# Four staging buffers for the expert weights, and their low halves made on VectorE

## The chip, the cores and the metric

The kernel runs on one core of a Trainium2 chip. The metric is device time in microseconds (us) of one execution; the times given are medians of several executions.

## The reference

The input x is (16, 256, 16, 16): 16 batches, 256 channels n, and 16 x 16 values (f, t) per channel. Two blocks are added to x, each behind a layer norm of its own:

```
x = x + conv(ln_c(x))                  # ASTGCN-like block, per batch
t = tokens(x)                          # 16 * 256 = 4096 tokens of 256 values
t = t + moe(ln_t(t))                   # 8 experts, the best 2 of each token

conv:  E = softmax(V_e @ sigmoid(prod + b_e))        # temporal attention
       S = softmax(V_s @ sigmoid(prod2 + b_s))       # spatial attention, 256 x 256 per batch
       out = sum_k  (cheb[k] * S)^T x Theta[k]       # graph convolution, k < 3
       y = relu(rw x + rb + conv1d(relu(out), tw) + tb);  layer norm over f of y
moe:   h = gelu(x w1[e] + b1[e]);  out = h w2[e] + b2[e]     # 256 -> 1024 -> 256
       layer norm of (x + out), gamma, beta, weighted by the gate
```

The expert weights, 8 x (256 x 1024 + 1024 x 256) float32 values, are used as two bfloat16 halves, a high one (the rounded value) and a low one (the rest), so that three bfloat16 products stand for one float32 product.

## The kernel before

The kernel has three stages. An opening (to some 60 us) normalises x over its channels and makes the temporal attention of all batches. The convolution stage (some 60 to 410 us) takes one batch per step. The expert stage (some 410 us to the end) goes over 39 tiles of 256 rows that were sorted by expert.

The convolution stage is a pipeline written out by hand. Every engine runs a function `step(f, q)` for f = -1 to 17; in it work of four batches stands side by side: a = f + 1 (spatial attention, first half), f (softmax, graph convolution), k = f - 1 (the 1d convolution, layer norm over f, new x) and d = f - 2 (token norm, router). On VectorE and, in the changed kernel, on GpSimd there is also g = f - 3 (placing of the rows). Each engine runs its instructions in the order in which they are written, and waits on semaphores that other engines raise. So a step of TensorE is a fixed list: the logits of f (L393), z of f (L381), the 1d convolution of k (L402 to L404), transposes of f (L412), the mean of k (L421), the transposes of d (L430), two products of a (L438, L457), the router of d (L447), the variance of k (L467), the graph convolution of f (L474), and near its end the transposes of `rep` for k (L487), which wait for VectorE.

`rep` is the inverse square root of the variance of k. VectorE makes it after L467 has brought the variance: `invert` has 13 links (L853, then Newton steps at L693 to L701, then the copy at L857), between them a drain each, and woven in between are the links of `choose`, the two best experts of batch d (L835 to L848). Then VectorE scales and adds (L891, L893) with the result of L487, and goes on to the next step: the maximum of the logits (L909), the softmax's scaling (L926, for which L412 waits), the token norm (L933), the centred y (L938), three products with `cheb` (L943), the copy of the router's logits (L947), the addition to prod2 (L950).

Beside this the weights of the experts are split. 64 chunks of 128 x 512 float32 values are loaded by SP's queue (L289), four per step, into two staging buffers. ScalarE makes the high half of a chunk (`split_hi`, L593) at four places spread over its step, GpSimd the low half (`split_lo`, L1102: staged value minus high half, to bfloat16) as soon as the high half is there. The load of a chunk waits until the low half of the chunk two before it is done. GpSimd's step is: four `split_lo` of f, then `stage_qq` (a small copy for batch a + 1, L1091), then the power that gives the token norm's 1/sigma of k (L1123), which waits for VectorE's next step, then four indirect DMAs that scatter the rows of d to the buffer `xbuf` in HBM (L1129).

Of the kernel before, what the change touches and what calls it, by code (L numbers as in the profile page):

```python
# [28 lines left out]
U32 = mybir.dt.uint32  # L29
ALU = mybir.AluOpType  # L30
# [4 lines left out]
B = 16  # L35
# [5 lines left out]
E = 8  # L41
# [6 lines left out]
WCH = 8  # L48
# [26 lines left out]
def metaformer_kernel(nc, xin, pack, wall, ebc, out):  # L75
    with ExitStack() as ctx:
# [42 lines left out]
        xn = [carve(512).rearrange("p (h n) -> p h n", h=2) for _ in range(2)]  # L119
        stage = [carve(512) for _ in range(2)]  # L120
        z = carve(2 * KC * 2 * P).rearrange("p (n h k c) -> p n h k c", n=2, h=2, k=KC)
# [11 lines left out]
        triB, onesB = carve(P // 2, BF16), carve(P // 2, BF16)  # L133
        small = carve(560)
        at = [0]

        def tiny(n, dt=F32):
            v = small[:, at[0]:at[0] + n]
            at[0] += n
            assert at[0] <= 560  # L140
            return v if dt == F32 else v.bitcast(dt)
# [61 lines left out]
        s_pack, s_xa = sem("pack_in"), [sem(f"xall_in{g}") for g in range(4)]  # L203
        s_wst = [sem(f"wstage_in{j}") for j in range(2)]
        s_setup, s_half = sem("conv_constants"), sem("pool_constants")
# [68 lines left out]
        def _(sp):  # L274
# [8 lines left out]
            def step(f, q):  # L283
                a, f, k, d = batches(f)
                if f is not None:
                    for j in range(4):
                        if not first(f) or j >= 2:
                            sp.wait_ge(s_wlo, 4 * f + j - 1)
                        sp.dma_start(stage[j % 2], wall[bass.ds(4 * f + j, 1)].rearrange("a p c -> p (a c)")).then_inc(  # L289
                            s_wst[j % 2], 16)  # L290
                if k is not None:
                    if not first(k):
                        sp.wait_ge(s_x1s, 16 * k)
                    sp.wait_ge(s_x1, k + 1)
                    sp.dma_start(out[bass.ds(k * N, N), :].rearrange("(h p) n -> p h n", p=P),
                                 xall[:, bass.ds(k, 1)].rearrange("p b h n -> p (b h) n")).then_inc(s_x1s, 16)
# [267 lines left out]
        def _(act):  # L564
# [25 lines left out]
            def split_hi(f, j):  # L590

                act.wait_ge(s_wst[j % 2], 16 * (2 * f + j // 2 + 1))
                act.activation(whi_f[:, bass.ds((4 * f + j) * 512, 512)], stage[j % 2], ACT.Copy).then_inc(s_whi, 1)  # L593

# [4 lines left out]
            def step(f, q):  # L599
# [19 lines left out]
                if d is not None:  # L619
                    act.wait_ge(s_tt, d + 1)  # L620
                    act.activation(tnT.rearrange("p d k -> p (d k)"), bank[1][:], ACT.Copy).then_inc(s_ttc, 1)
                if f is not None:
                    split_hi(f, 0)
                if a is not None:
# [8 lines left out]
                if f is not None:  # L633
                    z_copy(f, 1, 0)
                    z_copy(f, 1, 1)
                    split_hi(f, 1)
                if a is not None:
                    act.wait_ge(s_t1, a + 1)
                    act.activation(sig, sig, ACT.Tanh, scale=0.5).then_inc(s_th, 1)
                if f is not None:  # L640
                    split_hi(f, 2)
                if d is not None:
                    act.activation(rows[q][:, :, 1, 0:N], rows[q][:, :, 0, 0:N], ACT.Copy).then_inc(s_r1c, 1)
                if f is not None:
                    split_hi(f, 3)
                if d is not None:
                    act.wait_ge(s_gd, d + 1)
                    act.activation(ge, gd, ACT.Exp).then_inc(s_ge, 1)

            steps(act.Fori, step)  # L650
# [36 lines left out]
        def _(dve):  # L687
# [196 lines left out]
            def finish_x1(n, k):  # L884
# [15 lines left out]
                elif n == 4:  # L900
                    ts(vv2, mv2[:, :, 1], 1e-5, None, ALU.add).then_inc(s_mv, 1)  # L901

            def step(f, q):
                g = f - 3 if not isinstance(f, int) or f >= 3 else None
# [23 lines left out]
                if d is not None:  # L928
# [6 lines left out]
                    last.then_inc(s_tn, 1)  # L935
                if k is not None:
                    dve.wait_ge(s_mean, k + 1)
                    tt(cen, y, bank[6][:, 0:N].unsqueeze(1).broadcast_to([P, 2, N]), ALU.subtract).then_inc(s_cen, 1)  # L938
# [6 lines left out]
                if d is not None:  # L945
                    dve.wait_ge(s_rl, d + 1)
                    dve.tensor_copy(lg, bank[7][:, 2 * C:2 * C + 2 * E].rearrange("p (h e) -> p h e", h=2)).then_inc(s_lgc, 1)  # L947
                if a is not None:
                    dve.wait_ge(s_pr, a + 1)
                    tt(sig, bank[1][:], const("bs"), ALU.add).then_inc(s_t1, 1)  # L950
# [112 lines left out]
        def _(pool):  # L1063
# [12 lines left out]
            wlo_f = wlo_x[:, 0:E * WCH * 512]  # L1076
            whi_f = whi[:].rearrange("p e c -> p (e c)")


# [17 lines left out]

            def split_lo(f, j):

                pool.wait_ge(s_whi, 4 * f + j + 1)  # L1100
                at = bass.ds((4 * f + j) * 512, 512)
                pool.tensor_tensor(wlo_f[:, at], stage[j % 2], whi_f[:, at], ALU.subtract).then_inc(s_wlo, 1)  # L1102

            def step(f, q):
                a, f, k, d = batches(f)
                if f is not None:
                    if not first(f, 3):
                        pool.wait_ge(s_x1s, 16 * (f - 2))
                    split_lo(f, 0)
                    split_lo(f, 1)  # L1110
                if f is not None:
                    split_lo(f, 2)
                    split_lo(f, 3)
                if a is not None:
                    if not first(a):
                        pool.wait_ge(s_lr, a)
                    stage_qq(a + 1, q)
                if d is not None:
                    pool.wait_ge(s_r1c, d + 1)
                    pool.wait_ge(s_sc, 64 * d + 32)  # L1120
                if k is not None:
                    pool.wait_ge(s_mv, k + 1)
                    pool.tensor_tensor(rsd2, vv2, mhalf, ALU.pow).then_inc(s_pw, 1)  # L1123
                if d is not None:
                    pool.wait_ge(s_half, POOL_SET)
                    pool.wait_ge(s_ix, d + 1)
                    for h in range(2):
                        for s in range(2):
                            pool.indirect_dma_start(out=xbuf, out_offset=bass.IndirectOffsetOnAxis(idx[q][:, h, s:s + 1].bitcast(U32), 0),  # L1129
                                                    in_=rows[q][:, h, s, :], in_offset=None).then_inc(s_sc, 16)  # L1130

            steps(pool.Fori, step)


# [74 lines left out]
```

## Time and profile before

| | |
|---|---|
| median of 3 runs | 894.05 us (892.89 to 895.04) |
| profiled execution | 892.67 us, span 890.9 us, mean granted TensorE clock 0.956 |
| TensorE matmul busy | 774.4 us, 87% of the span |
| TensorE weight load busy | 638.7 us |
| VectorE busy | 586.9 us |
| ScalarE busy | 438.8 us |
| GpSimd busy | 394.6 us |
| GpSimd L1102 (`split_lo`) | 64 times, 74.3 us |
| ScalarE L593 (`split_hi`) | 64 times, 40.0 us |
| chain that ended last | PE 51%, DVE 17%, DMA 12%, issue 10%, POOL 4% |

PE is TensorE, PEld its weight load, DVE VectorE, ACT ScalarE, POOL GpSimd, SP SyncE; L12 is line 12 of the kernel. A busy share is an average over the three stages. What a change inside the convolution stage does is read from one of its steps: where TensorE stands still there, and what ended that wait. In the timelines the columns are the start from the span's start, the busy time in us, the engine, the line and operation, output and input, the count, and in brackets the engine's idle time before it and what ended it. The time of a group of merged instructions is from the first start to the last end.

### The profile page before, as it was taken

The page shows a single profiled execution, that of the slowest core. Times are in us where ns is not written, and L with a number is a line of the kernel's source. Part 1 is how long each engine was busy: PE and PEld are TensorE (multiplying, and loading weights), DVE is VectorE, ACT ScalarE, POOL GpSimd, SP SyncE. Part 2 cuts the span into 40 slices and gives each one's busy share as a digit, 9 for nine tenths or more (in the row PEclk, how much of TensorE's full clock was granted, in tenths as well). Part 3 has the DMA queues.
Part 4 walks back from the last instruction along what each step waited for, and adds up shares of the span by engine and source line. Part 5 has one row for each costly group of instructions (what it writes and reads, how often), then busy time and mean ns, then how long its engine had stood idle before and what let it go on. Part 6 is the DMA issues. An engine that isn't in the chain of part 4 may idle for free.

```text
span 890.9 us, 20514 instructions
## 1 busy us (share of the span) xinstructions
PE 774.4 (87%) x5469; PEld 638.7 (72%) x5470; DVE 586.9 (66%) x1852; ACT 438.8 (49%) x1063; POOL 394.6 (44%) x384
## 2 busy tenths in 40 slices
PE   1869998999999999741899999999999999999992
PEld 1636766777776777631788888888888888888881
DVE  6933677777776777753466667676666666666663
ACT  2416544445555555311655555555555555555550
POOL 5202344444545444423145444544455555445453
PEclk9869999999999999965899999999999999999996
DMA  9002222223222222215422222223322222332222
GB/s 328 1 1 60 71 84 84 83 94 107 89 89 95 94 93 85 84 47 177 158 33 46 46 44 46 47 47 47 47 47 47 39 44 47 47 47 47 48 38 24
DMA packets 45499, 62.52 MB, mean 70 GB/s; under 512 B 4448, under 2 KB 34912, under 8 KB 45216
## 3 DMA queue, kind: packets, MB, share of 16 engines
q1 hardware_dynamic: 29984, 42.11, 15.4%
q0 software_dynamic: 14400, 19.02, 12.9%
q10 hardware_dynamic: 1088, 1.07, 0.4%
q8 instruction: 12, 0.20, 0.1%
q14 instruction: 15, 0.12, 0.0%
HBM read 36.58 MB, written 25.60 MB: 70 GB/s over the span
## 4 chain that ended last, share of the span: by engine, by line
PE 51%; DVE 17%; DMA 12%; issue 10%; POOL 4%; DVEq 3%; POOLq 1%; SPq 1%; ACT 1%; ACTq 0%
PE bank L556 15%; PE bank L539 8%; DMA o<-wlo_x,work 6%; PE bank L381 5%; DMA work<-xbuf 4%; PE bank L393 3%; DVE work L701 2%; DVE work L697 2%; PE bank L457 2%; PE bank L438 2%; PE bank L447 2%; PE bank L467 2%; DVEq L957 2%; PE bank L513 2%; DVE work L734 2%
## 5 line engine op out<-in xcount | busy, mean ns | idle before, releaser
L678 ACT ACTIVATE work<-bank,cst 128x256 f32<-128x256 f32 x312 | 152.4, 488 | 183.9 <-PE bank L539 165.8
L556 PE MATMUL bank<-whi,work 128*128 x1248 | 206.7, 273 | 9.0 <-issue 7.2
L539 PE MATMUL bank<-wlo_x,whi 128*128 128x256 bf16 x1248 | 208.2, 274 | 0.0
L1156 POOL DMA_INDIRECT o<-wlo_x,work x78 | 134.1, 1719 | 113.5 <-DVE wlo_x L1057 98.3
L539 PE MATMUL bank<-wlo_x 128*128 128x256 bf16 x624 | 170.9, 274 | 0.0
L556 PE MATMUL bank<-wlo_x,work 128*128 x624 | 170.1, 273 | 0.0
L1028 DVE TENSOR_TENSOR work<-work 128x512 bf16<-128x512 f32 x156 | 105.2, 694 | 80.2 <-ACT work L679 80.2
L679 ACT ACTIVATE work<-bank,cst 128x256 bf16<-128x256 f32 x312 | 153.8, 493 | 0.0
L556 PEld LDWEIGHTS bank<-whi,work 128*128 128x128 bf16 x1248 | 119.2, 98 | 29.1 <-issue 15.0
L539 PEld LDWEIGHTS bank<-wlo_x,whi 128*128 x1248 | 122.8, 98 | 14.7
L1102 POOL TENSOR_TENSOR wlo_x<-work,whi 128x512 f32 (+1 forms) x64 | 74.3, 1162 | 80.9 <-ACT whi L593 80.6
L1145 POOL TENSOR_TENSOR work<-work 128x512 f32<-128x512 f32 x39 | 49.5, 1269 | 106.8 <-DMA o<-wlo_x,work 88.6
L474 PE MATMUL bank<-work 128*128 128x256 f32 x384 | 90.4, 386 | 0.0
L474 PEld LDWEIGHTS bank<-work 128*128 128x128 f32 x384 | 70.5, 190 | 8.6 <-issue 0.3
L1129 POOL DMA_INDIRECT xbuf<-work x64 | 63.2, 988 | 21.2 <-issue 15.0
L539 PEld LDWEIGHTS bank<-wlo_x 128*128 x624 | 61.4, 98 | 7.4
L556 PEld LDWEIGHTS bank<-wlo_x,work 128*128 128x128 bf16 x624 | 61.1, 98 | 7.1
L1123 POOL TENSOR_TENSOR work<-work 128x2 f32<-128x2 f32 x16 | 12.7, 797 | 106.0 <-DVE work L901 106.0
L593 ACT ACTIVATE whi<-work 128x512 f32 (+1 forms) x64 | 40.0, 625 | 29.8 <-DMA work<-wall 29.8
L1040 DVE TENSOR_TENSOR work<-work,bank 128x256 f32<-128x256 f32 x78 | 32.8, 421 | 28.1 <-PE bank L556 26.1
L381 PE MATMUL bank<-work 128*128 128x384 f32 x128 | 50.7, 499 | 0.0
L1152 POOL TENSOR_TENSOR work<-work,mvh 128x2 f32<-128x2 f32 x39 | 34.5, 885 | 24.8 <-DVE work L1046 22.3
(186 smaller groups left out, 1184.7 us busy)
## 6 DMA issues: line engine op xcount, KB each, us to landing
work<-wall SPq DMA_DIRECT2D x64, 256.0 KB, 2.7
work<-xbuf SPq DMA_DIRECT2D x39, 260.0 KB, 2.7
wlo_x<-xin SPq DMA_DIRECT2D x4, 1024.0 KB, 11.5
o<-wlo_x SPq DMA_DIRECT2D x16, 256.0 KB, 2.2
work<-ebc SPq DMA_DIRECT2D x1, 3072.0 KB, 12.5
cst<-pack SPq DMA_DIRECT2D x1, 2033.0 KB, 13.3
o<-wlo_x,work POOLq DMA_INDIRECT x78, 3.9
xbuf<-pad ACTq DMA_DIRECT2D x4, 260.0 KB, 3.7
```

The source lines that it names most:

```text
L381: pe.matmul(bank[2 + h][:, 0:KC * P], xn[q][:, h, nt * P:(nt + 1) * P], thB, start=True, stop=True).then_inc(s_z, 1)
L474: last = pe.matmul(bank[4][:, h * N:(h + 1) * N], z[:, n % 2, h, n // 2, :], am[:, n // 2, n % 2, :], start=(n == 0), stop=(n == 2 * KC - 1))
L539: last = pe.matmul(hp, wt[:, col:col + P], xt[q][:, d, :], start=(n == 0), stop=(n == 5))
L556: last = pe.matmul(bank[6 + a][:, 0:N], ht[p][:, c, a * P:(a + 1) * P], wt[:, col:col + N], start=(n == 0), stop=(n == 3 * FC - 1))
L593: act.activation(whi_f[:, bass.ds((4 * f + j) * 512, 512)], stage[j % 2], ACT.Copy).then_inc(s_whi, 1)
L678: act.activation(hf[j % 2][:, c % 2, :], hp, ACT.Gelu, bias=b)
L679: last = act.activation(hhi[q][:, c, :], hp, ACT.Gelu, bias=b)
L1028: tt(hlo[q][:, 2 * j:2 * j + 2, :], hf[j % 2], hhi[q][:, 2 * j:2 * j + 2, :], ALU.subtract).then_inc(s_lo, 1)
L1102: pool.tensor_tensor(wlo_f[:, at], stage[j % 2], whi_f[:, at], ALU.subtract).then_inc(s_wlo, 1)
L1129: pool.indirect_dma_start(out=xbuf, out_offset=bass.IndirectOffsetOnAxis(idx[q][:, h, s:s + 1].bitcast(U32), 0), in_=rows[q][:, h, s, :], ...
L1145: pool.tensor_tensor(r0[q], xrow[q][:, :, 0:N], gbb[:, 2, bass.ds(e, 1), :].broadcast_to([P, 2, N]), ALU.add)
L1156: pool.indirect_dma_start(out=out, out_offset=bass.IndirectOffsetOnAxis(gi[1 - q][:, a, 1:2].bitcast(U32), 0), in_=yo[:, a, :], in_offset= ...
```

## The change

Four staging buffers stand in place of two, each with a semaphore of its own. Two of them are those of before, one is new in the work area (in which `small` shrinks), and one is the first 512 columns of the constants, which hold u1 and u2 of the opening; its first load waits for the opening's product that reads u2 (`s_lh`). The load of chunk j of step f waits for `split_lo` of chunk j of step f - 1. ScalarE makes its four high halves behind everything else of its step. VectorE makes the low halves of the chunks of batch k = f - 1, so one step later: one between the token norm (L933) and the centred y (L938), three between the copy of the router's logits (L947) and the addition to prod2 (L950). GpSimd has none left; its power comes first in its step (for d, the same batch at the same time as before), then `stage_qq`, and then the scatter of g = f - 3, so that the last scatter stands behind the loop.

```
-        stage = [carve(512) for _ in range(2)]
+        stage = [carve(512), carve(512), cst[:, 0:512], carve(512)]
...
-        s_wst = [sem(f"wstage_in{j}") for j in range(2)]
+        s_wst = [sem(f"wstage_in{j}") for j in range(4)]
...   SP
                     for j in range(4):
-                        if not first(f) or j >= 2:
-                            sp.wait_ge(s_wlo, 4 * f + j - 1)
-                        sp.dma_start(stage[j % 2], wall[bass.ds(4 * f + j, 1)].rearrange("a p c -> p (a c)")).then_inc(
-                            s_wst[j % 2], 16)
+                        if not first(f):
+                            sp.wait_ge(s_wlo, 4 * f + j - 3)
+                        elif j == 2:
+                            sp.wait_ge(s_lh, 1)
+                        sp.dma_start(stage[j], wall[bass.ds(4 * f + j, 1)].rearrange("a p c -> p (a c)")).then_inc(
+                            s_wst[j], 16)
...   ScalarE: split_hi(f, 0) to split_hi(f, 3) taken from their four places, and at the end of step
+                if f is not None:
+                    for j in range(4):
+                        split_hi(f, j)
...   VectorE
+            def split_lo(f, j):
+
+                dve.wait_ge(s_whi, 4 * f + j + 1)
+                at = bass.ds((4 * f + j) * 512, 512)
+                tt(wlo_f[:, at], stage[j], whi_f[:, at], ALU.subtract).then_inc(s_wlo, 1)
...
                 if k is not None:
+                    if not first(k, 3):
+                        dve.wait_ge(s_x1s, 16 * (k - 2))
+                    split_lo(k, 0)
                     dve.wait_ge(s_mean, k + 1)
...
+                if k is not None:
+                    for j in range(1, 4):
+                        split_lo(k, j)
                 if a is not None:
                     dve.wait_ge(s_pr, a + 1)
...   GpSimd
+            def scatter(g, p):
+                pool.wait_ge(s_half, POOL_SET)
+                pool.wait_ge(s_ix, g + 1)
+                for h in range(2):
+                    for s in range(2):
+                        pool.indirect_dma_start(out=xbuf, ...).then_inc(s_sc, 16)
             def step(f, q):
+                g = f - 3 if not isinstance(f, int) or f >= 3 else None
                 a, f, k, d = batches(f)
-                if f is not None:
-                    if not first(f, 3):
-                        pool.wait_ge(s_x1s, 16 * (f - 2))
-                    split_lo(f, 0)
-                    split_lo(f, 1)
-                if f is not None:
-                    split_lo(f, 2)
-                    split_lo(f, 3)
+                if d is not None:
+                    pool.wait_ge(s_mv, d + 1)
+                    pool.tensor_tensor(rsd2, vv2, mhalf, ALU.pow).then_inc(s_pw, 1)
+                if g is not None:
+                    pool.wait_ge(s_r1c, g + 1)
+                    pool.wait_ge(s_sc, 64 * g + 32)
                 if a is not None:
                     if not first(a):
                         pool.wait_ge(s_lr, a)
                     stage_qq(a + 1, q)
...
+                if g is not None:
+                    scatter(g, 1 - q)
 
             steps(pool.Fori, step)
+            pool.wait_ge(s_r1c, B)
+            pool.wait_ge(s_sc, 64 * (B - 1) + 32)
+            scatter(B - 1, (B - 1) % 2)
```

## Rows read from the trace of the kernel before

**Rows 1.** Stretches: length, busy time of each engine, granted clock, DMA share, GB/s

```profile
237.45:257.73 20.28, 18.82 (x93) 14.36 (x93) 14.84 (x61) 10.47 (x23) 9.57 (x10) 1.00 0.29 91
500.00:600.00 100.00, 97.62 (x882) 85.92 (x881) 69.20 (x161) 55.94 (x146) 49.01 (x44) 1.00 0.29 47
```

**Rows 2.** Waits of TensorE, 60 to 400 us: total us, times, longest

```profile
PE bank L487 <- DVE work L857: 26.6, 16, 4.5
PE bank L412 <- DVE work L926: 1.6, 2, 1.4
```

**Rows 3.** Timeline, TensorE, three of the sixteen L487

```profile
94.58 0.44 PE L487 MATMUL bank<-cst,work 128*128 128x128 f32 x2 [0.52 <-DVE work L857]
...
256.72 0.44 PE L487 MATMUL bank<-cst,work 128*128 128x128 f32 x2 [1.46 <-DVE work L857]
...
378.10 0.44 PE L487 MATMUL bank<-cst,work 128*128 128x128 f32 x2 [2.59 <-DVE work L857]
```

**Rows 4.** Timeline, VectorE, from the variance to `rep` in one step

```profile
250.46 0.19 DVE L853 TENSOR_SCALAR work<-bank 128x32 f32<-128x32 f32 x1 [0.30 <-PE bank L467]
...
252.71 1.12 DVE L848 TENSOR_TENSOR work<-work 128x8 bf16<-128x8 bf16 x1
...
254.73 1.04 DVE L697 TENSOR_TENSOR work<-work 128x32 f32<-128x32 f32 x1
...
256.37 0.29 DVE L857 COPY work<-work 128x256 f32<-128x256 f32 x1
```

**Rows 5.** Timeline, VectorE, L853 of the steps f = 15 and 16, L857 of 16

```profile
370.68 0.19 DVE L853 TENSOR_SCALAR work<-bank 128x32 f32<-128x32 f32 x1 [1.81 <-PE bank L467]
...
391.25 0.19 DVE L853 TENSOR_SCALAR work<-bank 128x32 f32<-128x32 f32 x1 [1.67 <-PE bank L467]
...
395.36 0.29 DVE L857 COPY work<-work 128x256 f32<-128x256 f32 x1
```

**Rows 6.** Timeline, GpSimd, the last two `split_lo` of that step

```profile
252.65 1.16 POOL L1102 TENSOR_TENSOR wlo_x<-work,whi 128x512 f32 x1 [1.80 <-ACT whi L593]
254.57 1.15 POOL L1102 TENSOR_TENSOR wlo_x<-work,whi 128x512 f32 x1 [0.76 <-ACT whi L593]
```

**Rows 7.** Groups of VectorE, expert stage: count | busy us, mean ns

```profile
L1028 DVE TENSOR_TENSOR work<-work 128x512 bf16<-128x512 f32 x156 | 105.2, 694 | 80.2 <-ACT work L679 80.2
```

**Rows 8.** Timeline, VectorE, where the four low halves are to go

```profile
244.59 0.69 DVE L938 TENSOR_TENSOR work<-work,bank 128x512 f32<-128x512 f32 x1 [0.60 <-PE bank L421]
245.19 1.88 DVE L943 TENSOR_TENSOR work<-bank,cst 128x512 f32<-128x512 f32 x3
...
249.46 0.69 DVE L950 TENSOR_TENSOR work<-bank,cst 128x512 f32<-128x512 f32 x1 [2.27 <-PE bank L457]
```

**Rows 9.** Timeline, ScalarE, end of that step and start of the next

```profile
253.75 0.63 ACT L593 ACTIVATE whi<-work 128x512 f32 x1 [0.77 <-DMA work<-wall]
...
257.77 0.60 ACT L604 ACTIVATE work<-bank 128x512 f32<-128x512 f32 x1 [3.29 <-PE bank L474]
```

**Rows 10.** Line 289, the loads of the chunks

```profile
DMA to landing us min/median/max: 2.4/2.7/7.4
```

**Rows 11.** Timeline, GpSimd, first and last of the step's four scatters

```profile
242.84 1.06 POOL L1129 DMA_INDIRECT xbuf<-work  x1
...
246.74 0.96 POOL L1129 DMA_INDIRECT xbuf<-work  x1 [0.30 <-issue]
```

**Rows 12.** Timeline, TensorE, the product that `stage_qq` waits for

```profile
244.92 1.06 PE L438 MATMUL bank<-work 128*48 128x256 f32 x4
```

**Rows 13.** Timeline, all engines, behind the steps: two-input work beside a scatter

```profile
412.88 0.96 POOL L1129 DMA_INDIRECT xbuf<-work  x1 [0.31 <-issue]
413.37 0.48 DVE L1000 TENSOR_TENSOR work<-work,tcn 128x312 f32<-128x312 f32 x1
```

**Rows 14.** Stretch at the end of step 15

```profile
379.00:381.00 2.00, 1.31 (x4) 1.03 (x4) 1.83 (x11) 0.60 (x1) 0.00 (x0) 0.52 0.00 0
```

**Rows 15.** Chain that ended last: start, us, what; 1d convolution of step 16

```profile
383.57 0.85 PE bank L403 x2
```

More of the change, by code:

```diff
@@ L133, in metaformer_kernel @@
         triB, onesB = carve(P // 2, BF16), carve(P // 2, BF16)
-        small = carve(560)
+        small = carve(336)
         at = [0]
@@ L139, in tiny @@
             at[0] += n
-            assert at[0] <= 560
+            assert at[0] <= 336
             return v if dt == F32 else v.bitcast(dt)
@@ L590, in split_hi @@
             def split_hi(f, j):
-                act.wait_ge(s_wst[j % 2], 16 * (2 * f + j // 2 + 1))
-                act.activation(whi_f[:, bass.ds((4 * f + j) * 512, 512)], stage[j % 2], ACT.Copy).then_inc(s_whi, 1)
+                act.wait_ge(s_wst[j], 16 * (f + 1))
+                act.activation(whi_f[:, bass.ds((4 * f + j) * 512, 512)], stage[j], ACT.Copy).then_inc(s_whi, 1)
             def z_copy(f, nt, h):
@@ L621, in step @@
                     act.activation(tnT.rearrange("p d k -> p (d k)"), bank[1][:], ACT.Copy).then_inc(s_ttc, 1)
-                if f is not None:
-                    split_hi(f, 0)
                 if a is not None:
@@ L635, in step @@
                     z_copy(f, 1, 1)
-                    split_hi(f, 1)
                 if a is not None:
@@ L639, in step @@
                     act.activation(sig, sig, ACT.Tanh, scale=0.5).then_inc(s_th, 1)
-                if f is not None:
-                    split_hi(f, 2)
                 if d is not None:
                     act.activation(rows[q][:, :, 1, 0:N], rows[q][:, :, 0, 0:N], ACT.Copy).then_inc(s_r1c, 1)
-                if f is not None:
-                    split_hi(f, 3)
                 if d is not None:
@@ L901, in finish_x1 @@
                     ts(vv2, mv2[:, :, 1], 1e-5, None, ALU.add).then_inc(s_mv, 1)
+            wlo_f = wlo_x[:, 0:E * WCH * 512]
+            whi_f = whi[:].rearrange("p e c -> p (e c)")
+            def split_lo(f, j):
+                dve.wait_ge(s_whi, 4 * f + j + 1)
+                at = bass.ds((4 * f + j) * 512, 512)
+                tt(wlo_f[:, at], stage[j], whi_f[:, at], ALU.subtract).then_inc(s_wlo, 1)
             def step(f, q):
@@ L1075, in _ @@
                                         in_=pad[:, c, :], in_offset=None).then_inc(s_sc, 16)
-            wlo_f = wlo_x[:, 0:E * WCH * 512]
-            whi_f = whi[:].rearrange("p e c -> p (e c)")
             for b in range(3, B, 4):
@@ L1096, in _ @@
             pool.wait_ge(s_qq, 2)
[L1098 to L1102, printed above, removed]
+            def scatter(g, p):
[3 more added lines that the diff above has]
+                    for s in range(2):
+                        pool.indirect_dma_start(out=xbuf, out_offset=bass.IndirectOffsetOnAxis(idx[p][:, h, s:s + 1].bitcast(U32), 0),
+                                                in_=rows[p][:, h, s, :], in_offset=None).then_inc(s_sc, 16)
             def step(f, q):
+                g = f - 3 if not isinstance(f, int) or f >= 3 else None
                 a, f, k, d = batches(f)
-                if f is not None:
-                    if not first(f, 3):
-                        pool.wait_ge(s_x1s, 16 * (f - 2))
-                    split_lo(f, 0)
-                    split_lo(f, 1)
-                if f is not None:
-                    split_lo(f, 2)
-                    split_lo(f, 3)
+                if d is not None:
[4 more added lines that the diff above has]
+                    pool.wait_ge(s_sc, 64 * g + 32)
                 if a is not None:
@@ L1117, in step @@
                     stage_qq(a + 1, q)
[L1118 to L1130, printed above, removed]
+                if g is not None:
+                    scatter(g, 1 - q)
             steps(pool.Fori, step)
+            pool.wait_ge(s_r1c, B)
+            pool.wait_ge(s_sc, 64 * (B - 1) + 32)
+            scatter(B - 1, (B - 1) % 2)
             pool.wait_ge(s_gbb, 16)
```

## The prediction

> **What bounds the kernel now.** I read the page's shares first: TensorE is busy most of the time and VectorE is second, but these are averages over three stages. So the second view was a table of stretches, one per convolution step. A steady step lasts 20.28 us, and TensorE is busy for 18.82 of them [rows 1]; 13 steps look alike. TensorE misses 1.46 us per step, and that is all a change inside the step can win. The expert stage, 97.62 of 100 us busy, has no such gap, and the change does not touch it.
>
> The third view, the waits of TensorE, names the gap: 26.6 us in all before L487, 16 times, always until VectorE's L857 [rows 2]. The single waits are 0.52 in step 1, 1.26 to 1.56 in the 13 steady ones (19.0 together), 2.59 in step 15 and 4.50, the longest, in step 16 [rows 2, 3]. The other wait of TensorE for VectorE, L412 for L926, costs 1.6 us in the whole stage, 1.4 of it once. So the path of a step is: TensorE's list without a hole to the variance, VectorE's chain from L853 to L857 beside the graph convolution, and TensorE standing before L487 until that chain ends.
>
> The fourth view, VectorE's timeline, shows why the chain ends late. From L853 to the end of L857 it takes 250.46 to 256.66, 6.20 us; in step 16, where GpSimd makes no low half any more, the same links take 391.25 to 395.65, 4.40 us [rows 4, 5]. The 1.80 us sit in two instructions on 8 and 32 elements per partition: L848 with 1.12 and L697 with 1.04 [rows 4]. Each starts just after a `split_lo` of GpSimd (252.65 and 254.57) and ends with it, 0.02 and 0.05 us behind it [rows 4, 6]. VectorE stands still while GpSimd reads its two tiles.
>
> **The low halves leave GpSimd.** This removes both delays, 1.80 us of the chain. `rep` is then ready at 256.66 - 1.80 = 254.86; TensorE reaches L487 at 256.72 - 1.46 = 255.26 [rows 3]. VectorE is 0.40 us early, and TensorE has no wait: the gain of a steady step is its whole wait and no more, 19.0 us in 13 steps. In step 1 it is 0.5. In step 15 TensorE is ready at 378.10 - 2.59 = 375.51, and the chain from 370.68 ends at 375.08 plus what is added below [rows 3, 5]: 2.5. In step 16 GpSimd delays nothing, and there is nothing to win. Behind L487 the order of work is as before, so the next join, L926 before L412, keeps its distance to L487. What is late next is TensorE's own list.
>
> **Four low halves on VectorE.** The operation is in the trace under another line: L1028 subtracts a bfloat16 tile from a float32 one into bfloat16 at the same 128x512, 694 ns [rows 7]; back to back such instructions follow each 0.60 us (L943: three in 1.88) [rows 8]. That is 2.5 us of VectorE per step, all of it in idle time. The first one goes into the 0.60 us before L938, which costs nothing or 0.1, and the centred y has over a microsecond until the variance needs it. The other three (1.88) go into the 2.27 us before L950 [rows 8]. If they ran over, L950 and 0.30 us of idle time before L853 come next, then the 0.40 above. In step 15 and 16 the gap before L853 is 1.81 and 1.67 [rows 5]: nothing to 0.1 there, and 0.2 in step 16, where the chain is the path. The new waits are `s_whi`, raised a step earlier, and `s_x1s` for a batch stored two steps earlier; both are met when VectorE comes to them. Behind them stand L938 and L950, and for these TensorE. Were that cover gone, 2.5 us per step would come on the path.
>
> **Four high halves at ScalarE's end.** 4 x 0.63 = 2.5 us at most [rows 9]. They start when the exponential of the gates is done, at about 251.7 without the two waits for loads in between, and end at about 254.2. What stands behind them is L604, which the graph convolution releases at 257.77 - 1.46 = 256.3 [rows 9]: 2.1 us to spare. On the way ScalarE loses four places where it stood before other work; none of these was the last to arrive.
>
> **Loads, SP and the constants' place.** The load of chunk 0 is now released at about 244.6, those of 1 to 3 at 247.8 to 249.1, and they land in 2.7 us [rows 10], so by 252, before the fourth high half. The store of x1 behind them in SP's queue waits for L893 of the next step, as before. The wait for `s_lh` lies in the opening with no other load due. I take all of this at nothing.
>
> **GpSimd's order.** The power keeps its moment. The scatter, so far at 242.84 to 247.7, now stands behind `stage_qq`, which waits for L438, done at 245.98 [rows 11, 12]: 3.4 us later, to about 251.2. Its reader is L933 of the next step, not before 262. The last scatter stays behind L882 on either order. Nothing, unless the scatter meets VectorE (below).
>
> L1000, which reads two SBUF tiles, started at 413.37 inside a scatter (412.88 to 413.84) and took 0.48 for 312 elements [rows 13], where 512 take 0.69 [rows 7]. So I forecast no delay of VectorE by a scatter. The Trainium skill (SBUF — State Buffer, "SBUF: two separate sides") has a rule that speaks against the new place: VectorE and GpSimd share a pair of SBUF ports by an exclusive lock that is held for a whole instruction, and a VectorE instruction with two SBUF inputs needs it against a GpSimd one that reads SBUF. If the scatter, which reads its indices there, counts as one, that is the third rival.
>
> **Sum.** 0.5 + 19.0 + 2.5 - 0.2 = 21.8 us. Against the profiled execution that is 892.67 - 21.8 = 870.9; that execution lies 1.4 below the median of 894.05, from which I count: **872 us**.
>
> **Rivals.**
> 1. *The clock stays up at the end of the stage.* The granted clock is at its 2.4 GHz level until step 15 and at 0.52, close to the 1.2 GHz level, from 379 to 381 [rows 14], after TensorE stood 2.59 us before L487 [rows 3]. Without that wait the 1d convolution of step 16, six pairs of matmuls at 0.85 there [rows 15], or 5.1 us, may run at the higher level in half: 2.6 more, 869 us. For it: TensorE was working without a hole before. Against it: it soon waits again for ScalarE. Chance 0.25.
> 2. *Part of the gain is taken by the fuller VectorE*: semaphore and address work around the four new instructions, or a scatter that delays one of them. The cover is 0.4 at L487, 0.3 before L853, and 0.2 of the 2.27 - 1.88 before L950; beyond these 0.9 us each step pays. With 0.5 us per step left at L487, 6.5 us come back: 878.5, and 876 to 882 around it. Against it: that cover. Chance 0.13.
> 3. *Slower: the scatter takes GpSimd's old part.* Place: the three low halves before L950, beside the four scatters (0.96 each, 246.2 to 251.2 [rows 11]). If each of them waits for one whole scatter, they end at 247.1 + 3 x (0.96 + 0.60) = 251.8, L950 at 252.4, and L853 starts 1.9 us late. 1.9 less 0.4 is a wait of 1.5, as before; if a Newton link meets the last scatter too, 0.96 more, or 13 x 0.96 = 12.5: 894 to 907. It decides from a delay of 1.87 per step on. Against it: L1000 [rows 13]. Chance 0.04.
> 4. *Slower: loads.* Three loads and the scatter share the DMA engines. If a load lands later than 257.2, eight us after its issue, L604 and the 1d convolution are late; from 9.5 us on the step is longer than before. At one and a half times the longest seen, 7.4 (in the opening) [rows 10], that is 11.1 and 20 us in all: 914. Against it: the DMA share of a step is 0.29 [rows 1]. Chance 0.03.
> 5. *The chain is not shorter*: the delays are VectorE's own (drains) and fall together with `split_lo` by chance. Then 894. Against it: the ends 0.02 and 0.05 us apart, and step 16. Chance 0.04.
>
> **How the numbers follow.** The forecast has 0.51. The range goes from the clock's rival less a run's spread, 867.5, to the middle of the second rival, 879.5; it leaves out the far half of the second and the last three. About 0.2% (1.8 us) is what a measurement of this kernel can tell from no change. Faster: the forecast and rivals 1 and 2, 0.89. The same: rival 5 and a strip of 3, 0.05. Slower: 0.06.
>
> **What would show it.** In the changed profile: steps of 18.8 to 18.9 us; no wait at L487 in the 13 steady steps; L853 to the end of L857 in 4.4 us, with no link over 0.3; the first low half at 0.69 right before L938 and three right before L950, which still waits for L457; L593 four times in a row, ending before L604's release; the granted clock at L402 of step 16 tells the first rival from the forecast. I am wrong if L487 still waits by half a microsecond or more, if a `split_lo` takes over 0.8 beside a scatter, or if L604 waits for ScalarE's own queue, which would show as TensorE idle before L402.

## The result, and the profile after

The changed kernel takes 865.38 us (median of 4 runs, 864.05 to 866.43); the kernel before, timed beside it, 894.5 (892.89 to 895.04). The ratio is 0.9677, with a 95% interval of 0.9658 to 0.9696. The prediction said 872, with a range of 867.5 to 879.5: the direction was right and the delays by GpSimd went as forecast, but the time fell below the low end. The profiled execution is 865.13 us, against 892.67 before: 27.5 us less, where the sum said 21.8.

Lines of the two kernels that answer to each other, before and after: L474 and L476 (graph convolution), L487 and L489 (transposes of `rep`), L853 and L851, L857 and L855 (first and last link of VectorE's chain), L848 and L846, L697 and L695 (the two delayed links), L938 and L948, L950 and L963, L593 and L595 (`split_hi`), L604 and L606, L1129 and L1113 (scatter). `split_lo` is L908, now on VectorE.

The table of stretches, columns as in [rows 1], for one step from L395 to L395 and for the 1d convolution of step 16:

```profile
225.10:243.72 18.62, 18.62 (x93) 14.43 (x92) 15.25 (x65) 10.57 (x23) 4.90 (x6) 1.00 0.32 99
...
355.00:357.00 2.00, 2.00 (x10) 1.77 (x10) 1.83 (x9) 0.00 (x0) 0.00 (x0) 1.00 0.14 49
```

A step lasts 18.62 us and TensorE is busy in all of it; before, it was 20.28 with 18.82 busy [rows 1]. VectorE is busy 0.4 us more in a step (in the main four low halves, less the two delays), and GpSimd half as long as before. In the second stretch the granted clock is 1.00; at the same place of the kernel before it was 0.52 [rows 14].

The waits of TensorE, 80 to 370 us (total us, times, longest):

```profile
PE bank L489 <- DVE work L855: 5.1, 1, 5.1
```

One wait is left of sixteen [rows 2], the one of step 16, which has no graph convolution to hide the chain. TensorE's timeline in a steady step, and at the end of the stage:

```profile
238.10 5.00 PE L476 MATMUL bank<-work 128*128 128x256 f32 x22
242.93 0.38 PE L489 MATMUL bank<-cst,work 128*128 128x128 f32 x2
...
353.15 0.38 PE L489 MATMUL bank<-cst,work 128*128 128x128 f32 x2
...
354.79 0.70 PE L404 MATMUL bank<-work 128*128 128x256 f32 x2 [0.69 <-ACT work L606]
355.32 0.59 PE L405 MATMUL bank<-work 128*128 128x256 f32 x2
...
358.42 1.13 PE L423 MATMUL bank<-work,cst 128*128 128x256 f32 x4 [0.78 <-ACT work L616]
...
368.74 0.69 PE L489 MATMUL bank<-cst,work 128*128 128x128 f32 x2 [5.09 <-DVE work L855]
```

L489 at 242.93 has no wait, and it starts 0.17 us before the record of L476 ends (238.10 + 5.00 = 243.10). So the records of two matmuls overlap here (the profile models their ends); this detail becomes important below. The pairs of L404 to L406 follow each other every 0.43 us; before, 0.85 [rows 15].

VectorE in the same step:

```profile
231.38 0.68 DVE L908 TENSOR_TENSOR wlo_x<-work,whi 128x512 f32 x1
232.43 0.69 DVE L948 TENSOR_TENSOR work<-work,bank 128x512 f32<-128x512 f32 x1 [0.37 <-PE bank L423]
...
235.07 0.69 DVE L908 TENSOR_TENSOR wlo_x<-work,whi 128x512 f32 x1
235.68 0.68 DVE L908 TENSOR_TENSOR wlo_x<-cst,whi 128x512 f32 x1
236.28 0.68 DVE L908 TENSOR_TENSOR wlo_x<-work,whi 128x512 f32 x1
237.29 0.69 DVE L963 TENSOR_TENSOR work<-bank,cst 128x512 f32<-128x512 f32 x1 [0.33 <-PE bank L459]
238.29 0.19 DVE L851 TENSOR_SCALAR work<-bank 128x32 f32<-128x32 f32 x1 [0.30 <-PE bank L469]
...
238.70 0.18 DVE L691 TENSOR_SCALAR work<-work 128x32 uint32<-128x32 uint32 x1
...
240.55 0.16 DVE L846 TENSOR_TENSOR work<-work 128x8 bf16<-128x8 bf16 x1
240.80 0.19 DVE L695 TENSOR_TENSOR work<-work 128x32 f32<-128x32 f32 x1
...
242.40 0.29 DVE L855 COPY work<-work 128x256 f32<-128x256 f32 x1
```

The first low half stands ahead of L948, the other three ahead of L963, each 0.68 or 0.69 and 0.61 apart. L963 and L851 still wait for TensorE, so the splits lie in idle time. The chain from L851 to the end of L855 is 4.40 us (before 6.20), and the two links that took 1.12 and 1.04 [rows 4] take 0.16 and 0.19. ScalarE and GpSimd:

```profile
239.44 1.15 ACT L595 ACTIVATE whi<-work 128x512 f32 x2
240.49 0.61 ACT L595 ACTIVATE whi<-cst 128x512 f32 x1
241.01 0.61 ACT L595 ACTIVATE whi<-work 128x512 f32 x1
243.92 0.60 ACT L606 ACTIVATE work<-bank 128x512 f32<-128x512 f32 x1 [2.29 <-PE bank L476]
```

```profile
230.81 1.05 POOL L1113 DMA_INDIRECT xbuf<-work  x1 [0.17 <-issue]
...
234.70 0.96 POOL L1113 DMA_INDIRECT xbuf<-work  x1 [0.30 <-issue]
```

The four high halves end at 241.62, 2.3 us before L606. Two scatters (230.81 to 231.86, 234.70 to 235.66) run across a `split_lo` (231.38 and 235.07), and these take 0.68 and 0.69, as the others do.

### The profile page after: what moved, and what is told of

It is laid out like the page before. It is cut to its first block, busy times and chain, and to the rows that moved or that the text cites. A ratio compares the mean times of both kernels' runs of the same rounds, so it can differ in the third digit from the quotient of the medians.

```text
span 863.4 us, 20539 instructions
## 1 busy us (share of the span) xinstructions
PE 767.6 (89%) x5469; PEld 637.8 (74%) x5470; DVE 596.2 (69%) x1916; ACT 441.3 (51%) x1063; POOL 320.0 (37%) x320
## 3 DMA queue, kind: packets, MB, share of 16 engines
q0 software_dynamic: 14400, 19.02, 13.6%
## 4 chain that ended last, share of the span: by engine, by line
PE 38%; issue 33%; POOL 10%; DMA 8%; DVE 7%; DVEq 1%; POOLq 1%; ACT 1%; SPq 0%; ACTq 0%
PE bank L558 19%; PE bank L541 16%; POOL xbuf L1113 7%; DMA o<-wlo_x,work 4%; DMA work<-xbuf 2%; PE bank L515 2%; DVE work L732 2%; POOL work L1155 1%; DMA wlo_x<-xin 1%; DVE work L708 1%; POOL work L1148 1%; DVE wlo_x L1070 1%; DMA xbuf<-work 1%; DVE work L1065 1%; POOL o L1159 1%
## 5 line engine op out<-in xcount | busy, mean ns | idle before, releaser
L476 PE MATMUL bank<-work 128*128 128x256 f32 x384 | 90.5, 386 | 0.0
L476 PEld LDWEIGHTS bank<-work 128*128 128x128 f32 x384 | 70.5, 190 | 8.6 <-issue 0.3
L1113 POOL DMA_INDIRECT xbuf<-work x64 | 63.6, 994 | 21.9 <-issue 17.3
L1065 DVE SCALAR_TENSOR_TENSOR work<-work 128x256 f32<-128x256 f32 x78 | 34.3, 482 | 16.4 <-POOL work L1155 16.4
L515 PE MATMUL bank<-cst,work 128*128 128x128 f32 x156 | 25.1, 284 | 18.6 <-DMA work<-xbuf 17.1
```

What stands on the lines that cost most here:

```text
L476: last = pe.matmul(bank[4][:, h * N:(h + 1) * N], z[:, n % 2, h, n // 2, :], am[:, n // 2, n % 2, :], start=(n == 0), stop=(n == 2 * KC - 1))
L1065: stt(r[:, a, :], r[:, a, :], mrs[:, a:a + 1], be, ALU.mult, ALU.add)
```

## The experiments

Each kernel starts from the changed kernel, except the one with five idle matmuls in step 15, which starts from the kernel before. Times are medians; ratios are against the kernel before, timed on the same chip, with a 95% interval.

### The engine of the low halves, or their place: two kernels

GpSimd makes all four low halves again, for batch k, with everything else as in the change. In the first kernel they stand ahead of the scatter and so early in the step, in the second behind it and so beside VectorE's chain.

```
             def step(f, q):          # GpSimd
                 ...                  # power, stage_qq
+                if k is not None:    # first kernel: here
+                    if d is not None:
+                        pool.wait_ge(s_tn, d + 1)
+                    if not first(k, 3):
+                        pool.wait_ge(s_x1s, 16 * (k - 2))
+                    for j in range(4):
+                        split_lo(k, j)
                 scatter(g, 1 - q)
                                      # second kernel: here
```

> As the changed kernel (865.4 us), but the four low halves are GpSimd's again, for batch k = f - 1, behind stage_qq and the token norm (a wait for s_tn) and ahead of the scatter: by the changed kernel's timeline from about 231.5 to 236.2, beside VectorE work that reads at most one SBUF tile (L948, L953, L957, L963), and over before VectorE's chain (238.3 to 242.7). Theory (a two-input instruction of GpSimd holds up VectorE's two-input instructions, and the gain came from taking that off the chain): steps of 18.6 us and 863 to 868 us in all, no chain link over 0.3 us, although VectorE does none of the low halves. Rival (GpSimd's load as such slows the step, or VectorE had to take the work): steps of 19.5 us or more, 877 to 895.

> The same kernel with the four low halves behind GpSimd's scatter instead of ahead of it: about 235.7 to 240.4 in the same step, so that two of them lie beside VectorE's chain. Theory: links of the chain take up to 1.1 us again, the chain from L851 to L855 grows from 4.4 to 5.3 to 6 us, L489 waits 0.7 to 1.5 us, steps of 19.4 to 20.2, 875 to 888 us. Rival (the place of GpSimd's work does not matter): as the kernel with the work ahead of the scatter, within 2 us.

Measured, the first: 866.5 us (865.66 to 868.3), ratio 0.9702 (0.9679 to 0.9724), as the change within the error. Its steps are 18.6 us; a stretch of one, then GpSimd:

```profile
223.00:241.60 18.60, 18.60 (x94) 14.41 (x93) 12.75 (x60) 10.57 (x23) 9.41 (x10) 1.00 0.33 99
```

```profile
230.43 2.27 POOL L1111 TENSOR_TENSOR wlo_x<-work,whi 128x512 f32 x2 [1.17 <-DVE work L934]
...
233.77 1.16 POOL L1111 TENSOR_TENSOR wlo_x<-work,whi 128x512 f32 x1
```

GpSimd is busy for 9.41 us of the step again, as before the change (9.57 [rows 1]), and nothing is lost. From 230.43 to 234.93 VectorE works on tiles of which one lies in PSUM, or waits.

Measured, the second: 888.69 us (885.84 to 889.62), ratio 0.994 (0.9918 to 0.9962). Steps last 19.84. GpSimd and VectorE where they meet, and the wait behind it:

```profile
244.46 1.16 POOL L1111 TENSOR_TENSOR wlo_x<-cst,whi 128x512 f32 x1
245.58 1.15 POOL L1111 TENSOR_TENSOR wlo_x<-work,whi 128x512 f32 x1
```

```profile
244.95 0.23 DVE L833 MAX8 work<-work 128x8 f32<-128x8 f32 x2
245.25 1.53 DVE L691 TENSOR_SCALAR work<-work 128x32 uint32<-128x32 uint32 x1
```

```profile
250.64 0.44 PE L489 MATMUL bank<-cst,work 128*128 128x128 f32 x2 [0.99 <-DVE work L855]
```

L691, 0.18 us in the changed kernel, stands from 245.25 until 246.78, just after GpSimd's second instruction ends at 246.73; the whole chain is 1.34 late. So what the change bought is the distance in time between GpSimd's subtractions and VectorE's chain; which engine subtracts made no difference that can be measured (866.5 and 865.38). The Trainium skill (SBUF — State Buffer, "SBUF: two separate sides") says that VectorE and GpSimd share a pair of SBUF ports by a lock held for a whole instruction, which an instruction of VectorE needs if it has two SBUF inputs or runs in a 2-port mode. These rows agree with a lock for whole instructions: L691 sat through the rest of two of them. L691 has one input, which leaves the Trainium skill's second case for it; no run here shows in which mode it ran.

The second kernel came just above its expected 875 to 888. Its trace against that of the change: from step 1 to step 15 it loses 14.9 us (less 1.0 by which its step 1 starts earlier), step 15 pays 2.8 by a wait of 2.60 before L489, the 1d convolution of step 16 another 2.9 at a clock of 0.50, and 1.4 come until the first matmul of the experts. These are 21.0 of the 23.5 us between the two traces; the other 2.5 lie in the expert stage, and I can't assign them.

### The clock at the end of the stage

Five additions of 128x512 make VectorE's chain of step 15 late, and of that step alone. They compute nothing that is used.

```
                 dve.wait_ge(s_var, k + 1)
+                if isinstance(k, int) and k == B - 2:
+                    for i in range(5):
+                        if i in (2, 4):
+                            dve.drain()
+                        tt(prob.rearrange("p n m -> p (n m)") if i % 2 else sig, const("bs"), const("vs"), ALU.add)
```

> The changed kernel with five additions of 128x512 on VectorE (to tiles that are no longer read) behind the wait for the variance in step 15 alone: some 3.1 us, of which about 0.2 is hidden, so TensorE stands about 2.9 us before L489 of that step, as it did before the change (2.59). Theory (that stall brought the granted clock down for step 16): the clock is near 0.5 at the 1d convolution of step 16 again, its six pairs take 5.1 us in place of 2.6, and the whole is 5 to 6 us longer: 870 to 872 us. Rival (the clock stayed up for another reason, for instance where the drop falls in time): the clock is 1.0 there, and the whole is 2.9 us longer: 868 us.

Measured: 871.53 us (870.47 to 872.06), ratio 0.9747 (0.9726 to 0.9768), 6.1 above the change. TensorE at the end of step 15, and the stretch behind it:

```profile
355.46 0.44 PE L489 MATMUL bank<-cst,work 128*128 128x128 f32 x2 [3.06 <-DVE work L855]
...
358.41 1.06 PE L405 MATMUL bank<-work 128*128 128x256 f32 x2
```

```profile
357.00:359.00 2.00, 1.60 (x4) 1.34 (x5) 1.91 (x11) 0.34 (x1) 0.00 (x0) 0.50 0.00 0
```

The wait is back, and with it the lower clock (0.50, the 1.2 GHz level) and matmuls of 1.06 where the change has 0.59. The wait itself is 3.06 of the 6.1 us. From L404 to L423 TensorE takes 6.26 us instead of 3.63, 2.6 more, in the slower matmuls; the remaining 0.4 I can't assign.

The reverse, from the kernel before: five matmuls whose result is not used stand in the wait of step 15, so that TensorE is busy there. VectorE's chain is as late as ever.

```
+                    if isinstance(k, int) and k == B - 2:
+                        for _ in range(5):
+                            pe.matmul(bank[2][:, 0:N], const("cheb")[:, 0:P], const("cheb")[:, 0:N], start=True, stop=True)
                     pe.wait_ge(s_rep, k + 1)
```

> The kernel before (894.4 us) with five added matmuls of constants ahead of the wait at L487 of step 15 alone, 2.2 of the 2.59 us that TensorE stands there. Theory (the granted clock of step 16 fell because of that wait, and its share of the gain has nothing to do with the low halves): the clock is 1.0 at the 1d convolution of step 16, its six pairs take 2.6 in place of 5.1 us, and the whole is 2.6 us shorter: 891.8 us. Rival: the clock falls all the same, 894.4 us within 1.

Measured: 891.61 us (889.78 to 894.76, 12 runs) against 893.35, ratio 0.9984 (0.9973 to 0.9995).

```profile
378.77 0.44 PE L490 MATMUL bank<-cst,work 128*128 128x128 f32 x2 [0.45 <-DVE work L860]
...
380.46 0.70 PE L402 MATMUL bank<-work 128*128 128x256 f32 x2 [0.69 <-ACT work L607]
381.00 0.59 PE L403 MATMUL bank<-work 128*128 128x256 f32 x2
...
384.10 1.13 PE L421 MATMUL bank<-work,cst 128*128 128x256 f32 x4 [0.78 <-ACT work L617]
```

```profile
379.00:381.00 2.00, 1.31 (x8) 0.85 (x7) 1.68 (x8) 0.60 (x1) 0.00 (x0) 1.00 0.00 0
```

and in the kernel before:

```profile
379.79 1.22 PE L402 MATMUL bank<-work 128*128 128x256 f32 x2 [0.69 <-ACT work L604]
...
386.06 1.13 PE L421 MATMUL bank<-work,cst 128*128 128x256 f32 x4 [0.78 <-ACT work L614]
```

TensorE's transposes start no earlier than in the kernel before (378.77, there 378.10 [rows 3]), since the chain is as late, and yet the clock stays at 1.00. From the start of L402 to that of L421 the trace has 3.64 us instead of 6.27, the 2.6 that were expected. In the whole time 1.7 us show (0.45 to 2.4 by the interval), a little less. So it is TensorE's standing still before L487 in step 15 that brought the clock down.

### How much cover is left

The fourth low half is made twice, the second time inside VectorE's chain, behind the wait for the variance: 0.6 us more on the path.

```
-                        split_lo(k, j)
+                        split_lo(k, j, j < 3)     # j = 3 raises no semaphore here
                 ...
                 dve.wait_ge(s_var, k + 1)
+                split_lo(k, 3)
```

> The changed kernel with the fourth low half of each step made twice, the second time behind the wait for the variance, so 0.60 us more in VectorE's chain in all 16 steps. If the cover at L489 is the 0.40 us of the prediction, a steady step grows by 0.20 and the whole by 14 x 0.20 + 0.6 = 3.4 us: 869. If the single waits before L487 were read too short, because a matmul's record ends some 0.17 after the next one could start, the cover is about 0.2, the step grows by 0.4 and the whole by 14 x 0.4 + 0.6 = 6.2 us: 871.5.

Measured: 873.02 us (871.73 to 873.26), ratio 0.9763 (0.9742 to 0.9784), 7.6 above the change. The added instruction and the wait:

```profile
241.67 0.69 DVE L908 TENSOR_TENSOR wlo_x<-work,whi 128x512 f32 x1 [0.30 <-PE bank L469]
```

```profile
246.73 0.44 PE L489 MATMUL bank<-cst,work 128*128 128x128 f32 x2 [0.25 <-DVE work L855]
```

Steps last 19.10, 0.48 longer, for an instruction of 0.6 in the chain. So the cover is 0.6 - 0.48 = about 0.12, not the 0.40 of the sum. And the wait reads 0.25 where the step lost 0.48: half of it does not stand in the row. The timing below takes this up.

### ScalarE's high halves back at four places

```
+                    split_hi(f, 0)       # behind the copy of tnT
+                    split_hi(f, 1)       # behind z_copy(f, 1, 1)
+                    split_hi(f, 2)       # behind the tanh
+                    split_hi(f, 3)       # behind the copy of rows
-                if f is not None:        # end of the step
-                    for j in range(4):
-                        split_hi(f, j)
```

> The changed kernel (865.4 us) with ScalarE's four high halves back at their four places in the step; buffers, loads and VectorE's low halves as changed. Theory (the move to the step's end is needed because a chunk's load is released only by VectorE's low half of the step before, in the same step): the first high half waits for its load, released at 232.1 and landed some 3.2 us later, at about 235.3, in front of L626 (233.9 in the changed kernel); so L459 comes 0.6 us late, TensorE waits there, and a step takes 19.0 to 19.4 us: 871 to 876 us. Rival (the place of the high halves does not matter, only GpSimd's part did): 864 to 867 us.

Measured: 887.47 us (885.07 to 891.32), ratio 0.9939 (0.9918 to 0.9961), 22 above the change and outside what both theories gave. ScalarE at the first bad place, TensorE behind it (this step, and the graph convolution of the next), and two stretches of one step each:

```profile
243.73 0.63 ACT L595 ACTIVATE whi<-work 128x512 f32 x1 [2.14 <-DMA work<-wall]
```

```profile
245.06 1.12 PE L459 MATMUL bank<-work 16*128 16x256 f32 x4 [0.73 <-ACT work L629]
...
267.96 6.68 PE L476 MATMUL bank<-work 128*128 128x256 f32 x22
```

```profile
214.40:233.25 18.85, 18.53 (x92) 14.28 (x92) 15.10 (x64) 10.14 (x23) 4.89 (x6) 1.00 0.34 98
...
254.34:275.27 20.93, 20.39 (x94) 15.63 (x93) 15.26 (x65) 10.14 (x23) 4.89 (x6) 0.92 0.29 88
```

`split_hi` now stands ahead of work that TensorE needs, and waits 2.14 us for its load, since a load goes out only when the low half of a step before is done. In steps 3 to 14 TensorE waits 0.32 to 0.95 us before L459. That much was expected, and steps with only that last 19.0 to 19.1, and 19.8 in step 3, which waits longest (the first stretch above starts 0.17 us into its step, which lasts 19.02). But in eight of the twelve steps the clock also fell for a part of the graph convolution (mean 0.92 over the step), the 22 matmuls of L476 take 6.68 instead of 5.00, and the step 20.7 to 21.1. So the late ScalarE costs 0.4 to 1.0 us a step by itself and some 1.7 through the clock. The high halves at the end of ScalarE's step are a needed part of the change: at the four old places they wait for loads that VectorE now releases.

### Idle matmuls: can the rest of the low clock be won?

If the clock falls because TensorE stands still, matmuls that compute nothing could hold it up where other waits are left. Four kernels put such matmuls in waits (in the rows of L342 each counts twice): 56 at the end of the stage ("drain"), then 16 more in the opening, then those of the opening alone, and at last a shorter drain with them. The last two also make the low halves of batch 15 in step 17 instead of step 16.

```
+            def busy(n, b):
+                for _ in range(n):
+                    pe.matmul(bank[b][:, 0:N], const("cheb")[:, 0:P], const("cheb")[:, 0:N], start=True, stop=True)
...
+                    if beyond(k, B - 1):        # drain: step 16 (10), behind the steps 30, ...
+                        busy(10, 2)
                     pe.wait_ge(s_rep, k + 1)
...
+            busy(3, 0)                          # opening: 2, 1, 3, 3, 2, 1, 2, 2 ahead of waits
             pe.wait_ge(s_setup, 2)
```

> The changed kernel with 56 matmuls of constants into a bank that nobody reads any more, put on TensorE ahead of four waits of the drain between the convolution and the expert stage (10, 12, 4 and 30; each some 0.43 us at 2.4 GHz, so that each batch ends before its wait does). Theory (the lower granted clock in the drain follows TensorE's standing still, and costs on the path): the clock stays at 1.0 to the expert stage, L432, L449, L489, L515 and the first tile's matmuls take about half, 3 to 5 us less: 860.5 to 862.5 us. Rival (what is on the path there waits for VectorE, GpSimd and DMA and does not feel the clock, or the added work is late itself): 864 to 868 us.

Measured: 865.62 us (864.42 to 868.12), ratio 0.9698 (0.9677 to 0.972): no gain. TensorE:

```profile
362.14 6.25 PE L342 MATMUL bank<-cst 128*128 128x256 f32 x20
...
375.90 1.06 PE L456 MATMUL bank<-cst,work 128*128 128x8 f32 x8 [0.69 <-ACT work L635]
376.81 3.66 PE L342 MATMUL bank<-cst 128*128 128x256 f32 x8
```

The eight products of L456 take 1.06 and not 1.88 (L449 in the change), so the clock is up, but the idle matmuls ahead ran at the low one (8 in 3.66 us) and ended after what they were to cover. What is won at one place is paid at the next.

> The same with 16 more such matmuls in eight waits of the opening (42 to 68 us), where the granted clock falls at about 51 and comes back at about 65 us. Theory: L374, L440, L459 and L395 run there at the higher clock (1.9 to 1.05, 2.1 to 1.1, 3.8 to 1.9 us), about 4 us less again: 856 to 859 us. Rival: as the kernel with the drain alone, within 1 us, or longer, if the added matmuls are late.

Measured: 862.8 us (860.51 to 864.51), ratio 0.9664 (0.9646 to 0.9682), a gain, but not down to the expected 856 to 859. The end of the opening, in this kernel:

```profile
58.56 1.99 PE L407 MATMUL bank<-work,cst 128*128 128x256 f32 x8 [0.38 <-ACT work L661]
```

and the same place (L395) in the change:

```profile
60.91 3.78 PE L395 MATMUL bank<-work,cst 128*128 128x256 f32 x8 [1.45 <-ACT work L638]
```

The first logits come 2.35 us earlier and take 1.99 instead of 3.78, so that step 0 lasts 14.65 us and not 16.43.

> The changed kernel (865.4 us) with the 16 added matmuls of the opening alone, and the four low halves of the last batch moved from step 16 to step 17, where VectorE waits 3.8 us for L449. Theory: the opening gains about 4.1 us, as the trace of the kernel with both showed (L395 of step 0 starts 2.35 earlier, step 0 is 1.8 shorter), and step 16 loses its 0.2 us between L469 and L851: 861 us. Rival (what was gained there was the run's own spread): 864 to 866 us.

Measured: 861.03 us (859.53 to 862.88, 5 runs), ratio 0.9636 (0.9621 to 0.9651). No run of it is as slow as the fastest of the change (864.05). In the traces step 0 starts 2.35 us earlier and is 1.78 shorter, and from the variance to `rep` step 16 takes 5.89 instead of 6.15: 4.4 together. The medians differ by 4.35, the ratios by 3.7. Part of the 4.1 in the opening can be the spread of single executions: in the nine traces without added matmuls there, step 1 starts at 75.94 to 77.40 us, here at 73.21, so the gain there is 2.7 to 4.2. It beats both kernels.

> The same with fewer added matmuls in the drain as well (6, 11, 1 and 28 in place of 10, 12, 4 and 30), so that those ahead of L489 and L497 end in time. Theory (the drain's gain of 1.5 to 2 us at L432, L449 and L515 was given back by added work 0.9 and 1.1 us late): 859 to 860 us, L489 of step 16 again 6.2 us behind L469. Rival (the drain's path does not feel the clock): as without them, within 1 us.

Measured: 862.47 us (858.51 to 863.52), ratio 0.9645 (0.9623 to 0.9666): a trimmed drain adds nothing that can be told apart.

## Why the prediction came out as it did

By its steps:

1. **What bounds the kernel, and that the two long links are delays by GpSimd: right.** The links fell from 1.12 and 1.04 to 0.16 and 0.19, the chain from 6.20 to 4.40, and the kernel with GpSimd's work at another time is as fast as the change. The fifth rival (chain not shorter) fell.

2. **"The gain of a steady step is its whole wait and no more": wrong. This is the term that was too small.** A step shrank by 20.28 - 18.62 = 1.66 us, while its wait read 1.46 [rows 1, 3]. The prediction expected steps of 18.8 to 18.9 us; they last 18.62. From the start of step 1 to that of step 15 the trace gained 22.3 us, where the prediction had 0.5 + 19.0 = 19.5: 2.8 missing. Idle time in a row is counted from the end of the record ahead, but without a wait the next matmul starts about 0.17 before that end, as L489 does at 242.93, and the pair then takes 0.38 instead of 0.44. Three kernels agree on some 0.2 us per wait: 1.46 read and 1.66 lost before, 0.99 read and 19.84 - 18.62 = 1.22 lost with GpSimd beside the chain, 0.25 read and 0.48 lost with one more low half. Step 15 shows it too: 2.59 read, 2.76 gained, 2.5 forecast. Two steady steps, 2 and 3, gained only 0.04 more than they read; in them VectorE's chain lasts 4.71 us, L489 comes with its end and takes 0.44, and the row shows no wait all the same. That the overlap is the cause is worked out from these rows; no run took the overlap away.

3. **The clock was taken as a rival, chance 0.25, and came on top of the forecast.** L404 to L423 of step 16 lasts 3.63 us, before 6.27: 2.6 us, the size that the rival had worked out. Both experiments, the stall put into the change and the stall filled in the kernel before, show that the wait of step 15 was its cause. The prediction held the right row [rows 14] and named "it soon waits again for ScalarE" as the reason against. That wait, 0.69 before L404, is still there, and the clock stayed up.

4. **Step 16: 0.2 forecast, 0.59 lost.** From the variance to `rep` it takes 6.15 instead of 5.56. 0.2 is L851 behind three splits, as said; the other 0.4 comes from idle time of 0.44 inside VectorE's chain of step 16, where links at this place otherwise follow after 0.08, and I can't explain it:

```profile
367.59 0.19 DVE L695 TENSOR_TENSOR work<-work 128x32 f32<-128x32 f32 x1 [0.44 <-issue]
```

   The kernel that moved the splits of that batch away won 0.26 back.

5. **The base.** The profiled execution of before lay 1.38 us under its median, that of after 0.25 under its own: 1.1 us of the difference between forecast and median.

Together, from 872.25 (894.05 - 21.8): 2.8 in the steps, 0.3 in step 15, 2.6 of the clock, less 0.4 in step 16, 0.5 in small pieces elsewhere and 1.1 of the base make 6.9, and 865.4 is what is left. The range had room for the clock, which it took from the rival; the 2.8 of the steps is what took the time out of it, as 867.5 - 2.8 = 864.7 lies below the 865.38 measured.

Three more steps missed without a cost. **The cover before L489** was 0.40 in the sum; it is 0.12 by the experiment. TensorE is ready some 0.2 earlier than the row of its wait says, and the sum left out the 0.06 between the end of L857 (256.37 + 0.29 = 256.66 [rows 4]) and the start of L487 (256.72 [rows 3]). **The scatter** was to move 3.4 us back, behind `stage_qq` and L438; it starts 5.71 us after the step's logits (225.10), before 5.55 (logits at 237.29, scatter at 242.84 [rows 11]). `stage_qq` of batch a + 1 waits for a product of the step before, which I had taken for this step's. So the third rival had its four scatters in the wrong place: two of them met a split, and neither held it. By the Trainium skill's rule on the shared ports (SBUF — State Buffer, "SBUF: two separate sides"), a scatter that counts as a reader would have held them; these rows show no such hold. **The loads** land in 3.2 us (median), not 2.7 [rows 10], and ScalarE does not feel it.

The second rival (part of the gain taken by a fuller VectorE) did not come: the splits lie in idle time as worked out. The range failed on its low side because it ended one spread below the clock's rival taken with the sum as it stood: it had no room for a term that is too small in nearly all thirteen steps at once.

## What to carry to other kernels

Where nothing else is late behind it, a wait read before a matmul can be less than what its removal gives, here by some 0.2 us each time; compare the step's length with TensorE's list in a step that has no wait, if the trace has one. When a long stall of TensorE goes, look at the granted clock of what follows it, and add the two. And before work is moved to another engine to free VectorE from GpSimd, try to move it in time on the same engine: here GpSimd at another moment, with the four buffers and the later high halves of the change, was as good as VectorE.

## What the runs showed of the hardware

- VectorE can stand for more than one instruction of GpSimd: L691, 32 integers per partition and one input, took 1.53 us beside two subtractions of 1.16 and 1.15, and ended with the second. MAX8 beside the first of them took 0.23 for two. An indirect DMA of GpSimd beside a two-input subtraction of VectorE held nothing up (0.69).
- The granted clock did not follow the length of a single wait. The kernel before waits 1.26 to 1.56 us in every steady step and stays at 1.00 until step 15, where it waits 2.59. With the high halves spread, it falls in eight steps that wait 0.35 to 0.75 us before a small product (L459), and stays up in four that wait 0.32 to 0.95 there. What sets these apart the runs leave open.
